# Last layers of a graph network: affine terms folded into weights, norm by 16 tiles, result parts summed on GpSimd, a new timetable

## The edit

Four things, all in the last layers.

- H's norm scale and offset and its biases `b1` and `br` move into the weights. A normed row sums to zero, so feature 0 is replaced by a constant 1, row f of a weight becomes gamma[f] W[f] - gamma[0] W[0], and row 0 becomes bias + beta W. `FoldedAffine` does this once, in ten steps on VectorE with five matmuls. The two VectorE passes for scale and offset, the VectorE add of `b1` and the one-row matmul of `b2` go; VectorE now adds `b2` and scales the result, which ScalarE did; gelu reads PSUM directly, from two banks in turn.
- The norms of the side chain are taken in four pieces of 16 tiles instead of two halves of 32.
- `Combine` adds the two result parts on GpSimd, then one VectorE add to X.
- The timetable: the side chain is packed more densely, with fewer expert tiles beside it; the dispatch of half 0 now stands beside the last F tiles of half 1, and that of half 1 beside the last ten H pairs of half 0. H is planned at 2.6 us a pair instead of 2.8.

```diff
+    folded = m.act == "gelu"
+    b_down = None if m.gated else sc.sb("b_down", [P, E, D])
...
+    if folded:
+        flat = b_up[:, :, :].rearrange("p e f -> p (e f)")
+        loads.append((flat[0:1, :], g_in[m.src + "_b_up"]))
+        loads.append((flat[1:P, :], bcast(g_in[m.src + "_up_0"], [P - 1, E * H])))
...
+PIECES = ((0, 16), (16, 16), (32, 16), (48, 16))
+PIECE_GROUPS = 16 // GT
...
+                if self.affine:
+                    dve.memset(self.XM[:, t0:t0 + n, X0:X0 + 1], 1.0).then_inc(self.ln_ready, 1)
+            c = 1 if self.affine else 0
             for j in range(GT):
                 t = g * GT + j
-                last = normalise_tile(dve, self.XM[:, t, X0:X0 + D], self.X, self.MEAN, self.R, t)
-            last.then_inc(self.ln_chain if self.affine else self.ln_ready, 1)
-
-        def scale(g):
-            xn = self.XM[:, g * GT:(g + 1) * GT, X0:X0 + D]
-            dve.wait_ge(self.ln_chain, g * 2 + 1)
-            dve.tensor_tensor(xn, xn, bcast(self.gamma[:, :].unsqueeze(1), [P, GT, D]), ALU.mult).then_inc(self.ln_chain, 1)
-
-        def offset(g):
-            xn = self.XM[:, g * GT:(g + 1) * GT, X0:X0 + D]
-            dve.wait_ge(self.ln_chain, g * 2 + 2)
-            dve.tensor_tensor(xn, xn, bcast(self.beta[:, :].unsqueeze(1), [P, GT, D]), ALU.add).then_inc(self.ln_ready, 1)
+                last = dve.tensor_scalar(self.XM[:, t, X0 + c:X0 + D], self.X[:, t, c:D], self.MEAN[:, t:t + 1],
+                                         self.R[:, t:t + 1], ALU.subtract, ALU.mult)
+            last.then_inc(self.ln_ready, 1)
...
+class FoldedAffine:
+
+
+    STEPS, PARTS = 10, 4
+
+    def __init__(self, nc, sc, m, logits, weights, loaded, n_loads, bank):
+        self.nc, self.m, self.logits, self.bank = nc, m, logits, bank
+        self.w_up, self.first_row = weights[0], weights[3]
+        self.loaded, self.n_loads = loaded, n_loads
+        self.minus = sc.sb("minus_gamma0", [P, 1])
+        self.ready, self.chain = sc.sem("fold_ready"), sc.sem("fold_chain")
+
+    def folded(self, eng):
+        eng.wait_ge(self.ready, self.PARTS + 1)
+
+    def part(self, buf, q):
+        n = E // self.PARTS
+        return buf[:, q * n:(q + 1) * n, :].rearrange("p e f -> p (e f)")
+
+    def pe(self, pe):
+        beta = self.logits.beta[:, 0:1]
+
+        def offset_of(q):
+            def run(_):
+                if q == 0:
+                    pe.wait_ge(self.loaded, self.n_loads)
+                    pe.wait_ge(self.logits.loaded, self.logits.loads)
+                self.bank.before_write(pe, ("fold", q))
+                rhs = self.part(self.w_up, q) if q < self.PARTS else self.logits.gate[:, :]
+                self.nc.tensor.matmul(self.bank.bank[0:1, 0:rhs.shape[1]], beta, rhs, start=True,
+                                      stop=True).then_inc(self.bank.written, 1)
+            return run
+
+        return {2 * q: offset_of(q) for q in range(self.PARTS + 1)}
+
+    def dve(self, dve):
+        logits, gamma = self.logits, self.logits.gamma[:, 0:1]
+        links = Links(dve, self.chain)
+        link = links.link
+        dve.wait_ge(logits.loaded, logits.loads)
+        dve.wait_ge(self.loaded, self.n_loads)
+        link(dve.tensor_scalar(self.minus[:, :], logits.gamma0[:, :], -1.0, None, ALU.mult))
+        for q in range(self.PARTS + 1):
+            w, row = ((self.part(self.w_up, q), self.part(self.first_row, q)) if q < self.PARTS
+                      else (logits.gate[:, :], logits.gate_b[:, :]))
+            self.bank.wait_written(dve, ("fold", q))
+            link(dve.tensor_scalar(w, w, gamma, None, ALU.mult))
+            yield
+            link(dve.scalar_tensor_tensor(w, row, self.minus[:, 0:1], w, ALU.mult, ALU.add))
+            dve.tensor_tensor(w[0:1, :], row[0:1, :], self.bank.bank[0:1, 0:w.shape[1]], ALU.add).then_inc(self.bank.read, 1)
+            self.bank.wait_read(dve, ("fold", q))
+            dve.sem_inc(self.ready, 1)
+            yield
...
         def up(p):
             pe.wait_ge(self.xT_ready, p + 1)
-            if p >= 1:
-                pe.wait_ge(self.h_ready, p)
+            if p >= 2:
+                pe.wait_ge(self.act_ready, p - 1)
             for i in range(2):
                 e = experts.of(2 * p + i, 0)
-                last = nc.tensor.matmul(self.pUp[:, i * m.hidden:(i + 1) * m.hidden], self.xT[p % 2][:, i, :],
+                last = nc.tensor.matmul(self.pUp[p % 2][:, i * m.hidden:(i + 1) * m.hidden], self.xT[p % 2][:, i, :],
...
         def down(p):
             pe.wait_ge(self.hT_ready, p + 1)
             if p >= 1:
-                pe.wait_ge(self.y_ready, p)
+                pe.wait_ge(self.down_read, p)
             for i in range(2):
                 e = experts.of(2 * p + i, 1)
                 for c, (f0, nf) in enumerate(m.chunks):
-                    nc.tensor.matmul(self.pY[:, i * D:(i + 1) * D], self.hT[p % 2][:, i, c, :],
-                                     self.w_down[:, bass.ds(e, 1), c, :].rearrange("p o d -> p (o d)"),
-                                     start=(c == 0), stop=False)
-                last = nc.tensor.matmul(self.pY[:, i * D:(i + 1) * D], self.ones[0:1, :],
-                                        self.b_down[0:1, bass.ds(e, 1), :].rearrange("p o f -> p (o f)"),
-                                        start=False, stop=True)
+                    last = nc.tensor.matmul(self.pY[:, i * D:(i + 1) * D], self.hT[p % 2][:, i, c, :],
+                                            self.w_down[:, bass.ds(e, 1), c, :].rearrange("p o d -> p (o d)"),
+                                            start=(c == 0), stop=(c == C - 1))
             last.then_inc(self.down_done, 1)
 
-        return phases(None, turn, None, up, None, None, turn_h, None, down)
+        return phases(None, turn, None, up, None, turn_h, None, down)
...
         def gelu(p):
-            act.wait_ge(self.h_ready, p + 1)
+            act.wait_ge(self.up_done, p + 1)
             if p >= 2:
                 act.wait_ge(self.h_turned, p - 1)
-            nc.scalar.activation(self.act_h[p % 2], self.h[p % 2], ACT.Gelu).then_inc(self.act_ready, 1)
+            nc.scalar.activation(self.act_h[p % 2], self.pUp[p % 2][:, :].rearrange("p (i f) -> p i f", i=2),
+                                 ACT.Gelu).then_inc(self.act_ready, 1)
 
...
-        def finish(p):
-            u = p % self.SLOTS
-            self.slot_free(act, p)
-            act.wait_ge(self.down_done, p + 1)
-            for i in range(2):
-                last = nc.scalar.activation(self.y[u][:, i, :], self.pY[:, i * D:(i + 1) * D], ACT.Copy,
-                                            scale=self.weight[u][:, i:i + 1])
-            last.then_inc(self.y_ready, 1)
-
-        return phases(None, None, turn, None, None, gelu, None, turn_h, None, finish)
+        return phases(None, None, turn, None, gelu, None, turn_h)
 
     def dve(self, dve):
-        m = self.m
         experts = TileExperts(dve, self.TILE_E, self.route.routed)
 
-        def activate(p):
+        def tails(p):
             if p == 0:
                 dve.wait_ge(self.loaded, self.n_loads)
             self.tails(dve, p)
-            dve.wait_ge(self.up_done, p + 1)
-            if p >= 2:
-                dve.wait_ge(self.act_ready, p - 1)
+
+        def finish(p):
+            u = p % self.SLOTS
+            self.slot_free(dve, p)
+            dve.wait_ge(self.down_done, p + 1)
             for i in range(2):
-                e = experts.of(2 * p + i, 0)
-                last = dve.tensor_tensor(self.h[p % 2][:, i, :], self.pUp[:, i * m.hidden:(i + 1) * m.hidden],
-                                         self.b_up[:, bass.ds(e, 1), :].rearrange("p o f -> p (o f)"), ALU.add)
-            last.then_inc(self.h_ready, 1)
-
-        return phases(None, None, None, None, activate)
+                e = experts.of(2 * p + i, 1)
+                last = dve.tensor_tensor(self.yc[p % 2][:, i, :], self.pY[:, i * D:(i + 1) * D],
+                                         self.b_down[:, bass.ds(e, 1), :].rearrange("p o f -> p (o f)"), ALU.add)
+            last.then_inc(self.down_read, 1)
+            dve.wait_ge(self.down_read, p + 1)
+            for i in range(2):
+                last = dve.tensor_scalar(self.y[u][:, i, :], self.yc[p % 2][:, i, :], self.weight[u][:, i:i + 1], None,
+                                         ALU.mult)
+            last.then_inc(self.y_ready, 1)
+
+        return phases(None, None, None, None, tails, None, None, None, finish)
...
+    def pool(self, pool, h):
+        def add_both(g):
+            u = g % self.PARTS
+            pool.wait_ge(self.part_in[u], 32 * (g // self.PARTS + 1))
+            first, second = (self.part[u][:, k, :, :] for k in range(2))
+            pool.tensor_tensor(first, first, second, ALU.add).then_inc(self.both_ready, 1)
+
+        return phases(None, add_both)
+
     def dve(self, dve, h):
-        def add_first(g):
+        def add(g):
```

(155 more changed lines are left out.)

192 lines of the change are left out of this document (95 added, 97 removed).

## The program it belongs to

```python
# F: eight gated experts, two per token
h = silu(einsum('nc,ehc->neh', flat, w1)) * einsum('nc,ehc->neh', flat, w3)     # hidden width 341
y = einsum('neh,ech->nec', h, w2);  out = einsum('ne,nec->nc', gates, y)
x = x + out
# G: dense graph convolution, behind a layer norm
A_hat = A + I;  dis = (A_hat.sum(-1) + EPS) ** -0.5
x = x + relu(einsum('bnm,bmo->bno', dis * A_hat * dis, H @ W.T + b) * mask)
# H: eight gelu experts, two per token, behind a layer norm of its own
xn = (x - mu) * rsqrt(var + EPS) * gamma + beta
logits = einsum('bsd,de->bse', xn, Wr) + br;  top_vals, top_idx = top_k(logits, 2)
for e in range(8):
    h = gelu(einsum('bsd,dh->bsh', xn, W1[e]) + b1[e])                          # hidden width 256
    y = y + (einsum('bsh,hd->bsd', h, W2[e]) + b2[e]) * w_full[..., e, None]
x = x + y
```

## The kernel as it stood

| | |
|---|---|
| median of three runs | 2402.78 us (2400.47 to 2404.68) |
| the profiled execution | 2404.18 us, span 2402.4 us |
| busy share of the span | TensorE 72%, its weight loads 57%, VectorE 52%, ScalarE 39%, GpSimd 42% |
| granted TensorE clock, mean | 0.83 |
| DMA | 167.80 MB, mean 70 GB/s |

### One profiled run, no edit

How to read it: one execution, slowest core, us unless ns; L and a number is a source line. 1 busy time by engine, 2 the same in 40 slices (tenths; PEclk the granted TensorE clock), 3 DMA queues, 4 the chain that set the end, 5 groups by cost and what they waited for, 6 DMA issues and landing times. The chain is left out here.

```text
span 2402.4 us, 41069 instructions
## 1 busy us (share of the span) xinstructions
PE 1732.0 (72%) x10904; PEld 1379.3 (57%) x10904; DVE 1252.4 (52%) x3737; ACT 941.9 (39%) x2446; POOL 1000.0 (42%) x1019
## 2 busy tenths in 40 slices
PE   3999960089926994999465518999994088881994
PEld 2777660067725883999243516777873077760773
DVE  5999834168967674555587422225462045610322
ACT  2444431123305431444363105666663055430551
POOL 3999703724417000111010276774236622276442
PEclk9999955589967996999686558999997579875996
DMA  9940023211125101000001214224111221121524
GB/s 210 283 105 2 2 61 97 78 44 49 53 73 177 28 21 79 2 2 2 2 1 34 65 52 130 80 79 125 48 45 44 84 81 44 40 65 61 160 69 118
DMA packets 234025, 167.80 MB, mean 70 GB/s; under 512 B 45949, under 2 KB 218682, under 8 KB 232407
## 3 DMA queue, kind: packets, MB, share of 16 engines
q1 hardware_dynamic: 210423, 115.47, 19.3%
q0 software_dynamic: 23392, 49.71, 6.2%
HBM read 91.44 MB, written 78.59 MB: 71 GB/s over the span
## 5 line engine op out<-in xcount | busy, mean ns | idle before, releaser
L2662 POOL DMA_INDIRECT dram_H_result<-Z_y,Z_place x144 | 143.7, 998 | 237.1 <-ACT Z_y L2629 211.8
L2519 POOL DMA_INDIRECT dram_F_result<-Z_y,Z_place x144 | 142.8, 992 | 163.6 <-ACT Z_y L2490 144.3
L2507 DVE TENSOR_TENSOR Z_act_h<-Z_h,psum 128x341 f32<-128x341 f32 x144 | 73.6, 511 | 197.6 <-PE psum L2435 171.7
L2289 POOL DMA_INDIRECT dram_F_rows<-Z_XM,Z_F_rows x128 | 125.4, 980 | 97.9 <-DVE Z_F_rows L2248 59.2
L786 POOL TENSOR_TENSOR all_X<-all_X,all_L_ffn_bo 128x128 f32<-128x128 f32 x64 | 29.1, 455 | 324.1 <-DVE D_lnb L120 324.1
L2648 DVE TENSOR_TENSOR Z_h<-psum,Hw_b_up 128x256 f32<-128x256 f32 x144 | 54.8, 420 | 182.6 <-PE psum L2568 180.3
L2289 POOL DMA_INDIRECT dram_H_rows<-Z_XM,Z_H_rows x128 | 124.1, 969 | 39.0 <-issue 38.4
L116 DVE BATCH_NORM_STATS2 all_STATS<-all_X 128x6 f32<-128x128 f32 x512 | 120.4, 284 | 36.4 <-DVE all_X L409 10.3
L1805 POOL DMA_INDIRECT dram_B_result<-B_y,B_place x80 | 78.9, 986 | 131.2 <-DVE B_y L1792 89.7
L2558 PE MATMUL psum<-all_ident,Z_xt 128*128 128x128 f32 x144 | 32.2, 309 | 133.3 <-DMA Z_xt<-dram_H_rows 133.3
L351 POOL TENSOR_TENSOR A_k_wide<-A_qk,A_head_of 128x1024 f32<-128x1024 f32 x64 | 121.5, 1898 | 7.8 <-ACT A_qk L309 2.8
(11 more groups left out here) (419 smaller groups left out, 5067.5 us busy)
## 6 DMA issues: line engine op xcount, KB each, us to landing
dram_F_rows<-all_blank SPq DMA_DIRECT2D x1, 9504.0 KB, 56.3
dram_H_rows<-all_blank SPq DMA_DIRECT2D x1, 9504.0 KB, 78.0
Z_xt<-dram_F_rows SPq DMA_DIRECT2D x72, 132.0 KB
Z_xt<-dram_H_rows SPq DMA_DIRECT2D x72, 132.0 KB, 2.3
D_w<-in_L_ffn_Wr POOLq DMA_DIRECT2D x8, 1024.0 KB, 5.3
Z_part<-dram_F_result SPq DMA_DIRECT2D x32, 256.0 KB, 3.6
Z_part<-dram_H_result SPq DMA_DIRECT2D x32, 256.0 KB, 3.8
dram_B_rows<-all_blank SPq DMA_DIRECT2D x1, 5200.0 KB, 31.4
```

The source lines that it names most:

```text
L2289: pool.indirect_dma_start(self.rows.rearrange("n c -> (n c)").unsqueeze(1), bass.IndirectOffsetOnAxis(ap=self.ROWS[:, t, k:k + 1], axis=0) ...
L2507: dve.tensor_tensor(self.act_h[t % 2], self.h[t % 2], self.pGate[:, 0:m.hidden], ALU.mult).then_inc(self.act_ready, 1)
L2519: pool.indirect_dma_start(self.result, bass.IndirectOffsetOnAxis(ap=self.place[v][:, t % 2:t % 2 + 1], axis=0), self.y[u][:, t % 2, :], No ...
L2662: pool.indirect_dma_start(self.result, bass.IndirectOffsetOnAxis(ap=self.place[v][:, i:i + 1], axis=0), self.y[u][:, i, :], None, bounds_c ...
```

## Expected

TensorE was taken to bound the kernel wherever expert tiles run, idle in between while GpSimd dispatched. Savings of 30 + 15 + 20 + 20 + 27 = 112 us gave 2290 us, range 2235 to 2340 us.

## On the chip

Slower: a run takes 1.5% more time than it did.

The changed kernel takes 2437.66 us (median of four runs, 2430.09 to 2447.41) against 2401.77 us for the kernel before on the same chip: ratio 1.015, interval 1.0112 to 1.0188. It is slower, by 35.9 us, where 112 us less were forecast. Its profiled execution has a span of 2435.5 us.

The account below looks back on a forecast made before the run.

Parts of the forecast that it names:

- bound the kernel wherever expert tiles run: Expert tile stretches: TensorE was claimed busy 49.87 of 50 us in F at full clock, 2.3 us a tile.
- the fold was said to fill idle time: Last layers: fold, extra square roots and extra additions were claimed to fill idle time, with no term in the sum.
- the wait for the dispatch: Ahead of H half 0: some 45 us of waiting go, some 35 stay; 30 us net after the chain's 15.
- a warm start: Start of H: TensorE already warm instead of at a granted clock of 0.50, some 15 us saved.
- the chain: Side chain of half 0: planned tighter than TensorE's work allows, it gives back about 15 us.
- H half 0: 26 pairs beside the side chain: 20 us from bias matmuls removed, 20 us from shorter waits in that chain.
- The dispatch was priced at 137 us: Dispatch of half 0 beside the last 44 F tiles: 108 GpSimd sends x 1.27, against 101 us of TensorE work.
- The chance named for a slower kernel: Denser in-order side chain stalls expert tiles, a dozen us at 16 group steps, dispatch waits kept: about 2440 us; slower 0.04.
- it would hardly gain: Dispatch of half 1 beside ten pairs: 107 us of sends against about 31 us of work, so the wait largely stays.
- The last stretch: Last H stage: 36 pairs at 0.75 us less each save 27 us, about 3.1 us a pair.
- the closing combine: End of the kernel: fed by DMA, it hardly changes.
- the extra additions fill idle time: Extra additions fill idle time; GpSimd's two sends, 2.6 us a pair, stay just below the pair time.

## Review

### Why the prediction was wrong

**The main cause of the measured outcome, 2437.66 us instead of 2401.77, is in F half 0, the stretch in which TensorE works through the first 72 F tiles. The forecast took it as unchanged; it went from 171.9 to 230.2 us.** Two things did this. The new timetable plans these tiles 2.43 us apart with offsets written for 2.3. That moved TensorE's turn of the next tile behind the down matmuls, next to the up matmul that waits for ScalarE's copy of it: a tile took 2.83 us instead of about 2.3. And the folded weights brought a new load, a 1016 KB broadcast to 127 partitions, which stood in the queue among the loads of tile rows and left TensorE without rows for 20.5 us. With the spacing put back alone the kernel took 2408.03 us, with the weight loads moved forward alone 2423.45, with both 2382.8: 54.9 us less than the changed kernel, more than the loss of 35.9. The new spacing of these tiles alone, put into the kernel before, made it 24.8 us slower. Two steps failed here. TensorE, busy for the whole window at 2.3 us a tile before, was said to bound the kernel wherever expert tiles run; the rate hung on the order of its instructions, not on its work alone. And the fold was said to fill idle time, with nothing in the sum for its loads.

**The larger miss against the forecast is in the side chain and the dispatch of half 0.** With both faults of F half 0 put right the kernel still took 2382.8 us, 92.8 above the forecast of 2290 and outside its range. A gain of 45 us was forecast for half 0 (30 from the wait for the dispatch, 15 from H's first pairs finding TensorE at a higher clock, a warm start); the chain and its dispatch lost 30.7 us. That the wait would go was right: TensorE's wait for the rows of H half 0 fell from 82.5 to 3.6 us, further than to the 35 forecast. The time returned elsewhere.

The term that failed most is the chain, which was sized as TensorE's work. The timetable gives it 87 us with 22 tiles in it, and the forecast added 15; it took 155.5. In the kernel before, 64 tiles ran in the time of the chain, TensorE was busy 186.1 of 191.0 us and was the bound, and the chain's own latency did not show. Taking tiles away bares that latency. Run with no tiles planned beside it, the chain took 112.4 us, with TensorE busy 69.2 us of it and its clock down to 0.50 in parts. With 22 tiles in the same fixed order (both repairs in) it took 160.6, which is 48 us more for 51 us of tile work at 2.3 us a tile. At full clock that would be almost nothing overlapped; the mean granted clock was 0.81, so the tile work itself was longer, and the two effects are not split. Moving those 22 tiles behind the chain, 2.3 us apart, brought 2341.54 us, 41.3 less than with them in it. That run moved the tiles and changed their spacing beside the dispatch at once, so the 41.3 us are not split between the two either.

The dispatch was priced at 137 us by GpSimd's sends, 3.1 us a tile, and took 146.2, 3.33 us a tile. TensorE stood 33.5 us there in 45 waits for ScalarE's copy of the turned h, the same kind of fault as in F half 0, from a spacing of 3.05 us. The warm start did not bring its 15 us either: around H's first pairs the granted clock was 0.75 and 0.83 in two windows of 20 us, against 0.50 and 0.76 before, but from the last dispatch to the first H result 31.4 us passed instead of 22.0. Why is open.

**The chance named for a slower kernel, a denser side chain that stalls on every engine, gave 2440 us and was close in its number only, by luck.** Its own terms, a dozen us at each of 16 group steps, are 192 us and do not lead to 2440. It assumed that the chain and both dispatch waits stayed as costs; the chain in fact got 35.5 us shorter and the waits fell. The net loss came in with F half 0.

**H half 0 was right in its number.** Forecast were 40 us, half from the removed one-row bias matmuls and half from shorter waits in its side chain; measured were 38.6. All of it lies beside the side chain of half 1, where 46 result tiles were sent in 131.8 us instead of 48 in 170.6. The dispatch behind it took 111.7 us instead of 111.5, and that it would hardly gain was forecast. No run separates the matmuls from the waits, so the split is not shown.

**The last stretch was right in direction and mis-sized.** Forecast 27 us, measured 19.3, and the closing combine, forecast hardly to change, gave 4.9 back. The term that failed is "the extra additions fill idle time". A pair took 3.4 us where 3.1 were forecast, because GpSimd, with two sends a pair near its bound already, also did additions of 1.28 us and waited for their data in its queue. With the additions back on VectorE (both repairs in) the kernel took 2366.19 instead of 2382.8 us, and a pair 3.07 us.

The computing that the fold needs, five matmuls and ten steps on VectorE, was not measured by itself. The kernel that carries it and both repairs has an F half 0 of 172.3 us, as before (171.9), so it does not explain the loss.

### What to carry to other kernels

Offsets of an order table that are good at one spacing can be bad at another, as here at 2.43 and 3.05 us instead of 2.3: take the offsets modulo the spacing and compare the resulting order on each engine before anything else is judged, for a stretch that "does not change" too. A latency chain can cost nothing while another engine is the bound beside it, and show its full length once the filler is taken away; size it by its own latency, not by its work. A new load in a queue that feeds a busy engine has a price too: look at its shape and at what stands behind it. Before work moves to an engine that "has idle time", look at the rate of that engine in the stretch where it is next to the bound.

### What the runs showed of the hardware

A short VectorE instruction that starts beside a GpSimd addition can last as long as the addition. From the timeline of the changed kernel:

```profile
1703.62 1.87 DVE L1985 TENSOR_SCALAR all_MEAN<-all_MEAN 128x16 f32<-128x16 f32 x1
...
1704.16 1.28 POOL L2784 TENSOR_TENSOR Z_part<-Z_part 128x512 f32<-128x512 f32 x1
...
1706.34 2.82 DVE L1988 TENSOR_TENSOR Z_lnG_half<-Z_lnG_half 128x16 f32<-128x16 f32 x1
...
1706.61 2.51 POOL L2784 TENSOR_TENSOR Z_part<-Z_part 128x512 f32<-128x512 f32 x2
```

Both VectorE instructions work on 16 columns, for which its neighbours take 0.17 us, and the ends coincide with GpSimd's (1705.49 and 1705.44; 1709.16 and 1709.12). The Trainium skill, in "SBUF — State Buffer", section "SBUF: two separate sides", describes the port pair that VectorE and GpSimd share as an exclusive lock: whichever starts first has it for the whole instruction, and the other fully blocks. On VectorE's side it names instructions in a 2-port mode or with two SBUF inputs. The ends fit that. The starts do not: VectorE's are recorded 0.54 and 0.27 us ahead of GpSimd's, and yet VectorE's instructions were the ones that lasted. In the chain no cost of this is seen: with the additions taken off GpSimd it took 156.2 us, within the 152.7 to 160.6 of the kernels that have them.

A 1016 KB broadcast to 127 partitions held the loads of tile rows behind it for up to 40.0 us, and for up to 42.0 us in the kernel with the tile spacing put back. With the broadcast issued ahead of the first tile load they landed in 2.0 to 2.5 us. It was seen at one place in the program, and the same broadcast to 128 partitions was not tried in its stead.
